# Turning the feed-forward weights once and scaling the turned pieces, in a modulated attention and feed-forward block

## The edit

The plain weights are transposed once, in slots 7 to 10, into the PSUM bank; ScalarE copies them one slot later into the buffer Wb, after the query weights in it have been used. From batch 2 on GpSimd multiplies the turned pieces Wb by gb_bc, a row of gb broadcast to 128 partitions, and writes them over Wd; this is a tensor_tensor in place of a tensor_scalar, and stands in GpSimd's order after the even groups in place of the odd ones. The row is loaded for each batch from 2 to 7 by a DMA of 256 KB. ScalarE forms WH from the scaled piece in SBUF and then copies the piece into the PSUM bank, from where VectorE subtracts as before, now waiting for that copy. TensorE no longer transposes weights in slots 11 to 54 and 56 to 59; batches 0 and 1 are as before. The head's plain WH and WL come from Wb. Left out below are hunks that only merge semaphores: sb_out and c_out become one (the two loads that follow now wait for both stores), and c_heads becomes a count of g_rows.

```diff
@@ -33,7 +33,10 @@
     return 56 + k if b == B else 8 * b - 5 + k
 
 
+
+
 FOLDS = {fold_slot(b, k): (b, k) for b in range(1, B + 1) for k in range(NC)}
+PLAIN = {7 + k: k for k in range(NC)}
 
 
 def build(nc, x, xh, WqT, WkT, WvT, WoT, bo, lna, BDs, rows, columns, masks, w, cT, wmod, ident, out):
...
@@ -68,6 +71,7 @@
         sb_bc = sb("sb_bc", [P, 2, D])
 
         TA = sb("TA", [P, NC, COLUMNS, B])
+        gb_bc = sb("gb_bc", [P, D])
 
         s32 = sb("s32", [P, 2, NB * HALF])
         bn = sb("bn", [P, 6])
...
@@ -128,7 +132,6 @@
         bo_bc, gate_tmp = att[:], odd[:]
         Wfirst = [Wb[:, n, :] for n in range(NC)]
         Wsecond = [odd[:], att[:], sq[:, 0, :], sq[:, 1, :]]
-        Wscaled = Wfirst
         Wplain = [Wd[:, n, :] for n in range(NC)]
         gate_sign = sb("gate_sign", [P, NC * B])
         cTs = sb("cTs", [P, NC, B])
...
@@ -147,6 +150,10 @@
             return a.rearrange("p (n b) -> p n b", b=B)
 
         sign, size = by_column(gate_sign[:]), by_column(own[:, 352:384])
+
+
+        def turned(b, k):
+            return Wb[:, k, :] if b == B else Wd[:, k, :]
 
         def mods(i):
             return by_column((bb, ps[:, W_BANK, :])[i][:, 0:32])
...
@@ -273,13 +281,12 @@
             sp.dma_start(BD[:], BDs).then_inc(bd_in, 16)
             load_x(4)
             sp.wait_ge(rows_cp, 4)
-            sp.dma_start(mod_dram[SB], sb_rows).then_inc(sb_out, 16)
+            sp.dma_start(mod_dram[SB], sb_rows).then_inc(cs_out, 16)
             sp.wait_ge(wt_mm, NC)
             sp.dma_start(Wb[:], chunked(WqT)).then_inc(wq_in, 16)
-            sp.dma_start(mod_dram[C], c_rows_all).then_inc(c_out, 16)
-            sp.wait_ge(sb_out, 16)
+            sp.dma_start(mod_dram[C], c_rows_all).then_inc(cs_out, 16)
+            sp.wait_ge(cs_out, 32)
             mod_row(sb_bc[:, 1, :], 1, SB, sb_in[1])
-            sp.wait_ge(c_out, 16)
             mod_row(c_bc[:, 1, :], 1, C, c_in[1])
             sp.wait_ge(mod_mm, 1)
             sp.dma_start(Wv[:], chunked(WvT)).then_inc(wv_in, 16)
...
@@ -298,6 +305,13 @@
                     mod_row(sb_bc[:, b % 2, :], b, SB, sb_in[b % 2])
                 if 1 <= t and t + 5 < GROUPS:
                     load_x(t + 5)
+                if t % 2 == 1 and t + 3 < GROUPS:
+                    b = (t + 3) // 2
+                    if b == 2:
+                        sp.wait_ge(columns_out, 16)
+                    else:
+                        sp.wait_ge(wscaled, NC * b)
+                    mod_row(gb_bc[:], b, GB, gb_in)
                 if t == 11:
                     sp.wait_ge(lg_mm, 4 * ITERS)
                     sp.dma_start(Wo[:], chunked(WoT)).then_inc(wo_in, 16)
...
@@ -380,13 +394,16 @@
                 if b == 0:
                     pool.wait_ge(wd_done, c1 // HALF)
                     pool.wait_ge(gb_col, 1)
-                elif b == 2:
-                    pool.wait_ge(q_mm, 1)
-                elif b > 2:
-                    pool.wait_ge(wt_mm, NC * b)
                 for c in range(c0, c1):
                     nc.gpsimd.tensor_scalar(dst[c], Wd[:, c, :], TA[:, c, GB, b:b + 1], 1.0,
                                             ALU.mult, ALU.mult).then_inc(wscaled, 1)
+
+            def scale_turned(b):
+                pool.wait_ge(gb_in, 16 * (b - 1))
+                pool.wait_ge(plain_cp, NC)
+                pool.wait_ge(wt_low, NC * b)
+                for k in range(NC):
+                    nc.gpsimd.tensor_tensor(turned(b, k), Wb[:, k, :], gb_bc[:], ALU.mult).then_inc(wscaled, 1)
 
 
             def centre_diagonals():
...
@@ -409,8 +426,8 @@
                 modulate(g)
                 if g - 1 > FILLING:
                     from_grid(g - 1)
-                if g % 2 == 1 and 3 <= g < GROUPS - 1:
-                    scale_weights((g + 1) // 2, Wscaled)
+                if g % 2 == 0 and g >= 4:
+                    scale_turned(g // 2)
                 if g + 3 < GROUPS:
                     sum_by_dma(g + 3)
                 if g == 1:
...
@@ -441,10 +458,25 @@
                 A.activation(XH[:, n % 2, :], ps[:, XT_BANK + n % 2, :], ACT.Identity).then_inc(xh_done, 1)
 
             def weight_high(b, k, bank):
-                if k == 0 and b >= 2:
-                    act.wait_ge(y_done, 8 * (b - 1))
+                if b >= 2:
+                    if k == 0:
+                        act.wait_ge(y_done, 8 * (b - 1))
+                    if b < B:
+                        act.wait_ge(wscaled, NC * b + k + 1)
+                    else:
+                        act.wait_ge(plain_cp, NC)
+                    A.activation(WH[:, b % 2, k, :], turned(b, k), ACT.Identity).then_inc(wt_high, 1)
+                    act.wait_ge(wt_low, NC * b + k)
+                    A.copy(ps[:, bank, :], turned(b, k)).then_inc(w_copied, 1)
+                    return
                 act.wait_ge(wt_mm, NC * b + k + 1)
                 A.activation(WH[:, b % 2, k, :], ps[:, bank, :], ACT.Identity).then_inc(wt_high, 1)
+
+            def keep_plain(k):
+                act.wait_ge(wt_mm, NC * 2 + k + 1)
+
+                act.wait_ge(q_mm, 1)
+                A.copy(Wb[:, k, :], ps[:, W_BANK, :]).then_inc(plain_cp, 1)
 
             def normalise(g, h):
                 if h == 0:
...
@@ -576,6 +608,8 @@
                     high_part(q + 1)
                 if q - 1 in FOLDS:
                     weight_high(*FOLDS[q - 1], W_BANK)
+                if q - 1 in PLAIN:
+                    keep_plain(PLAIN[q - 1])
                 if q == 0:
                     deviations(1, 1)
                     for h in range(2):
...
@@ -628,12 +662,18 @@
                     m = TR(dst[:, k * P:(k + 1) * P], src[:, k * P:(k + 1) * P], idf[:])
                 m.then_inc(signal, 1)
 
+
             def weight_turn(b, k, bank):
-                if b < B:
+                if b < 2:
                     pe.wait_ge(wscaled, NC * (b + 1))
-                if b > 0:
-                    pe.wait_ge(wt_low, NC * b + k)
-                src = Wfirst if b == 0 else Wsecond if b == 1 else Wscaled if b < B else Wplain
+                if b == 1:
+                    pe.wait_ge(wt_low, NC + k)
+                if b == 2:
+                    if k == 0:
+                        pe.wait_ge(wt_low, NC * 2)
+                    else:
+                        pe.wait_ge(plain_cp, k)
+                src = (Wfirst, Wsecond, Wplain)[b]
                 for c in range(NC):
                     m = TR(ps[:, bank, c * P:(c + 1) * P], src[c][:, k * P:(k + 1) * P], idf[:])
                 m.then_inc(wt_mm, 1)
...
@@ -839,8 +879,10 @@
                 head_work(q)
                 if q == 3:
                     pe.wait_ge(hs_sa, 1)
-                if q in FOLDS:
+                if q in FOLDS and FOLDS[q][0] == 1:
                     weight_turn(*FOLDS[q], W_BANK)
+                if q in PLAIN:
+                    weight_turn(2, PLAIN[q], W_BANK)
 
         @block.vector
         def _(dve):
...
@@ -1119,6 +1161,8 @@
                 if k == 0 and b >= 2:
                     dve.wait_ge(y_done, 8 * (b - 1))
                 dve.wait_ge(wt_high, NC * b + k + 1)
+                if b >= 2:
+                    dve.wait_ge(w_copied, NC * (b - 2) + k + 1)
                 TT(WL[:, b % 2, k, :], ps[:, bank, :], WH[:, b % 2, k, :].bitcast(F32),
                    ALU.subtract).then_inc(wt_low, 1)
 
```

More of the change, by code:

```diff
@@ L176, in build @@
         (ga_mm, c_mm, s_mm, rows_mm, rows_cp, gate_mm, v_row, c_rows, s_rows, gb_col, rows_turned, columns_cp,
-         columns_out, sb_out, c_out, g_rows, u_first, h_first, c_heads, xd1_done, s32_done) = (
+         columns_out, cs_out, g_rows, u_first, h_first, xd1_done, s32_done) = (
             sem(n) for n in (
                 "ga_mm", "c_mm", "s_mm", "rows_mm", "rows_cp", "gate_mm", "v_row", "c_rows", "s_rows", "gb_col",
-                "rows_turned", "columns_cp", "columns_out", "sb_out", "c_out", "g_rows", "u_first",
-                "h_first", "c_heads", "xd1_done", "s32_done"))
-        bd_done, hs_sa, bdm_done = sem("bd_done"), sem("hs_sa"), sem("bdm_done")
+                "rows_turned", "columns_cp", "columns_out", "cs_out", "g_rows", "u_first",
+                "h_first", "xd1_done", "s32_done"))
+        bd_done, hs_sa, bdm_done, gb_in, plain_cp, w_copied = (
+            sem(n) for n in ("bd_done", "hs_sa", "bdm_done", "gb_in", "plain_cp", "w_copied"))
         (exp_c, silu_done, mod_mm, wd_done, wscaled, wt_mm,
@@ L700, in product @@
                 if n == 0:
-                    pe.wait_ge(g_rows, 3)
+                    pe.wait_ge(g_rows, 4)
                 M(bank, pick[:, b:b + 1].to_broadcast([P, P]), G[:], start=False, stop=True).then_inc(y_done, 1)
@@ L788, in head_work @@
                 if q == 0:
-                    pe.wait_ge(c_heads, 1)
+                    pe.wait_ge(g_rows, 2)
                     pe.wait_ge(wt_low, NC)
@@ L931, in gate_bias_rows @@
                 W_.tensor_copy(G[0:B, :], row).then_inc(g_rows, 1)
```

(6 more changed lines are left out.)

## The program it belongs to

```python
# x (8, 1024, 512), c (8, 512), wmod (512, 3072), weight (512, 512), bias (512,)
mod = (_silu(L0_c) @ L0_wmod).reshape(L0_c.shape[0], 6, 1, -1)
sa, ca, ga, sb, cb, gb = (mod[:, 0], mod[:, 1], mod[:, 2], mod[:, 3], mod[:, 4], mod[:, 5])
ga = (2 * (ga >= 0) - 1) * jnp.maximum(jnp.abs(ga), 0.25)
gb = (2 * (gb >= 0) - 1) * jnp.maximum(jnp.abs(gb), 0.25)
h = _layernorm(x, axis=-1) * (1 + ca) + sa
x = x + ga * attention(h, ...)     # three rounds; only the first 16 tokens of a batch and
                                   # 16 of 32 channels of a head attend, the rest gives bo
h = _layernorm(x, axis=-1) * (1 + cb) + sb

# the feed-forward part: both operands are rounded, in blocks of 32 along the
# contraction, to the grid of a 6-bit float and scaled back
def _mx_quantize(t, eps=1e-30):
    rows, K = t.shape
    blocks = t.reshape(rows, K // BLOCK_SIZE, BLOCK_SIZE)
    scales = jnp.maximum(jnp.max(jnp.abs(blocks), axis=-1) / FP6_E2M3_MAX, eps)
    q = _nearest_on_grid(blocks / scales[..., None], _GRID)
    return (q, scales)
xd = (xq * xs[..., None]).reshape(x2.shape)
wd = (wq * ws[..., None]).reshape(w2.shape)
ffn = xd @ wd.T + bias
x = x + gb * ffn                   # gb: one row of 512 for each of the 8 batches
```

## Where the time went without the edit

| what | value |
|---|---|
| median time | 368.61 us |
| the profiled execution, its own time | 368.72 us |
| the profiled execution, span | 366.9 us |
| TensorE (PE) busy | 324.2 us, 88% |
| VectorE (DVE) busy | 285.1 us, 78% |
| ScalarE (ACT) busy | 223.2 us, 61% |
| GpSimd (POOL) busy | 219.7 us, 60% |
| chain that ended last | PE 43%, DVE 28%, ACT 10%, issue 8%, DMA 4%, POOL 3% |
| scaling one weight chunk on GpSimd (L388), 28 of them | 687 ns each |
| high part of a tile on ScalarE (L441) | 590 ns each |
| adding the result on VectorE (L1170) | 680 ns each |

### One profiled run, no edit

How to read it: one execution, slowest core, us unless ns; L and a number is a source line. 1 busy time by engine, 2 the same in 40 slices (tenths; PEclk the granted TensorE clock), 3 DMA queues, 4 the chain that set the end, 5 groups by cost and what they waited for, 6 DMA issues and landing times.

```text
span 366.9 us, 6399 instructions
## 1 busy us (share of the span) xinstructions
PE 324.2 (88%) x2322; PEld 247.8 (68%) x2322; DVE 285.1 (78%) x499; ACT 223.2 (61%) x505; POOL 219.7 (60%) x139
## 2 busy tenths in 40 slices
PE   3887498787999799989999998979999989995894
PEld 1213365576888686777888677768887877784783
DVE  5894977948568995799888589797877989699732
ACT  3257566583975967785978498847695875221210
POOL 2064838078995878479959694968686767402000
PEclk9999699989999999999999999999999999998999
DMA  7998999971788829795879488947772972020122
GB/s 197 403 356 299 344 223 261 313 234 46 178 236 136 196 100 211 192 163 184 186 215 210 137 192 210 200 145 136 267 155 86 228 169 116 1 108 8 71 102 86
DMA packets 22934, 66.95 MB, mean 182 GB/s; under 512 B 2371, under 2 KB 2500, under 8 KB 18934
## 3 DMA queue, kind: packets, MB, share of 16 engines
q1 hardware_dynamic: 15360, 51.83, 42.1%
q0 software_dynamic: 7392, 14.68, 25.2%
q10 hardware_dynamic: 150, 0.02, 0.1%
HBM read 49.39 MB, written 17.14 MB: 181 GB/s over the span
## 4 chain that ended last, share of the span: by engine, by line
PE 43%; DVE 28%; ACT 10%; issue 8%; DMA 4%; POOL 3%; SPq 2%; DVEq 0%; ACTq 0%; POOLq 0%
PE ps L694 8%; PE ps L695 8%; PE ps L699 7%; PE ps L677 5%; DMA X<-in_wmod 4%; DVE XL L1115 4%; DVE amax L1137 4%; DVE Q L1156 3%; ACT U L458 3%; DVE WL L1122 3%; DVE DD L1163 3%; PE ps L638 2%; DVE X L1170 2%; ACT XH L441 2%; PE ps L611 2%
## 5 line engine op out<-in xcount | busy, mean ns | idle before, releaser
L694 PE MATMUL ps<-WH,XH 128*128 128x512 f32 x256 | 108.4, 423 | 1.3 <-DVE X L1170 0.6
L695 PE MATMUL ps<-WL,XH 128*128 128x512 f32 x256 | 102.3, 399 | 0.0
L369 POOL TENSOR_TENSOR U<-U,c_bc 128x1024 f32<-128x1024 f32 x31 | 75.7, 2443 | 30.8 <-ACT U L458 30.6
L441 ACT ACTIVATE XH<-ps 128x512 fp32r<-128x512 f32 x64 | 37.7, 590 | 75.4 <-PE ps L677 75.2
L1115 DVE TENSOR_TENSOR XL<-ps,XH 128x512 fp32r<-128x512 f32 x64 | 43.9, 686 | 47.8 <-ACT XH L441 47.6
L376 POOL TENSOR_TENSOR U<-U,sb_bc 128x1024 f32<-128x1024 f32 x31 | 74.3, 2396 | 4.5 <-POOL U L369 0.2
L699 PE MATMUL ps<-WH,XL 128*128 128x512 f32 x256 | 68.6, 390 | 0.0
L458 ACT ACTIVATE U<-X,nmr,rstd 128x512 f32<-128x512 f32 x64 | 48.3, 808 | 30.2 <-DVE nmr L1130 27.0
L694 PEld LDWEIGHTS ps<-WH,XH 128*128 128x128 f32 x256 | 49.5, 193 | 10.9 <-issue 1.1
L695 PEld LDWEIGHTS ps<-WL,XH 128*128 128x128 f32 x256 | 49.7, 194 | 8.7
L699 PEld LDWEIGHTS ps<-WH,XL 128*128 128x128 f32 x256 | 48.3, 189 | 10.6
(11 more groups left out here) (218 smaller groups left out, 437.0 us busy)
## 6 DMA issues: line engine op xcount, KB each, us to landing
X<-in_x SPq DMA_DIRECT2D x16, 1024.0 KB, 7.2
out<-X SPq DMA_DIRECT2D x15, 1024.0 KB, 6.2
X<-mod_scratch POOLq DMA_DIRECT2D x14, 1024.0 KB, 12.8
X<-in_wmod SPq DMA_DIRECT2D x2, 1024.0 KB, 14.6
sb_bc<-mod_scratch SPq DMA_DIRECT2D x7, 256.0 KB, 11.7
c_bc<-mod_scratch SPq DMA_DIRECT2D x7, 256.0 KB, 10.7
X<-in_wmod SPq DMA_DIRECT2D x2, 512.0 KB, 4.8
Wd<-in_w SPq DMA_DIRECT2D x1, 1024.0 KB, 10.7
```

Source lines behind the costliest of these rows:

```text
L369: nc.gpsimd.tensor_tensor(a, a, spread(c_bc[:, b % 2, :]), ALU.mult).then_inc(u_done, 2 if g == 0 else 1)
L694: M(bank, XH[:, n % 2, r], WH[:, b % 2, k, :], start=k == 0, stop=False)
L695: M(bank, XH[:, n % 2, r], WL[:, b % 2, k, :], start=False, stop=False)
```

## On the chip

New time over old: 0.9745, so faster.

The changed kernel takes 360.38 us (median of four runs, 358.41 to 365.75) against 368.84 us in the same comparison, a ratio of 0.9745 with a 95% interval of 0.9697 to 0.9793: about 9.4 us faster, or 2.5%. The ratio leaves out executions in a slower state, more than 1.5% above the fastest of their kernel, such as the one of 365.75 us, and so it shows more than the two medians do. The forecast was 363.0 us in a range of 355 to 371.

What follows compares the result with a forecast made beforehand. TensorE was taken to set the pace mid-run, with VectorE close behind. Of about 15 us taken from TensorE (10.3 turns, perhaps 5 waits), ScalarE and VectorE return more than half, leaving 5 to 6: 363.0 us, range 355 to 371.

Steps and rivals of the forecast that it cites:

- TensorE sets the pace in the middle: 220 to 260 us: TensorE busy 36.03 of 40 us; 24 turned pieces fewer in batches 2 to 7, 0.43 us each, save 10.3 us.
- The wait of the turns for VectorE: Batches 2 to 7: most of the turns' wait for VectorE's low part goes, 3.3 us in 160 us, perhaps 5 us.
- ScalarE and VectorE give back more than half: Weight slots: ScalarE's added copies and VectorE's later low parts return more than half of about 15 us taken from TensorE.
- The fear: 28 slots: ScalarE's extra waits and copy delay the next tile's high part, about 0.6 us each, 17 against 15, about 371 us.
- The plain pieces only move: Four plain weight pieces move from the end to slots 7 to 10, worth nothing in sum.
- GpSimd costs nothing: GpSimd's row-wise product: 1.23 us for 0.69, 2.2 us more per batch, in a place where it waits 4.29 us anyway.

## Afterwards

### Why the prediction was right, and which step of it missed

**The main cause.** (A slot is the work of one tile. A turn is the transposition of one weight piece by TensorE, after which ScalarE takes the piece's high part and VectorE its low part.) The kernel got 2.5% faster (ratio 0.9745, 0.9697 to 0.9793) because TensorE no longer transposes 28 weight pieces in the slots from 11 on, and that has two parts, which came out about equal. With four idle transposes put back into each of these 28 slots and nothing else, the ratio to the kernel before was 0.9893, 5.5 us of the gain gone; with only TensorE's wait for VectorE's low part of the previous piece put back, 0.9874, 4.8 us gone; with both, 1.0044, 11.0 us gone, the whole gain and 1.6 us more. Each single part is uncertain by about 3 us, the two together by 2.2: the runs show that the two make up the gain, but not that they are equal.

**TensorE sets the pace in the middle: right, but only about half of its time counts.** The forecast read this from a stretch in which TensorE was busy 36 of 40 us and VectorE 34, and counted each piece at its full distance to TensorE's next work, 0.43 us, 10.3 us for 24. The distance itself was right: quiet slots shrank by 0.41 to 0.45 us. But 28 pieces of 0.43 us, put back alone, cost 5.5 us and not 12.0, and cutting each turn of the kernel before to one transpose of four took off 8.7 us of TensorE's time and gave 4.1 us. In other slots the freed time runs into a wait for VectorE, which is nearly as full: the changed kernel's products wait 5.1 us for VectorE's addition of a result, where the kernel before waited 0.6, and with one transpose in four the slots that had a wait for the low part stayed as long as they were (6.32 us for 6.33 in slot 13).

**The wait of the turns for VectorE: right in kind and about right in size.** The forecast took 5 us for it in six batches, from 3.3 us in the stretch it looked at. The trace of the kernel before has 6.3 us of it in those six batches and 4.9 more in the turns of the plain pieces near the end, which the forecast left out; a further 2.4 us, in batch 1, stay. Put back alone in all 28 slots it costs 4.8 us. It comes from the single PSUM bank: the next piece may not be written until the last has been read, and in order behind that stands TensorE's next tile. No run gave the turns a second bank, so what that would have been worth is open. The Trainium skill, in "PSUM — Partial Sum Buffer", section "PSUM bank collisions raise a hardware error", says that TensorE and VectorE must not use one bank in the same quadrant (32 of the 128 partitions) at the same time, whatever the columns, so the wait could not simply be left out; no run here shows a collision.

**ScalarE and VectorE give back more than half: this step failed.** The forecast took 15 us off TensorE (10.3 of turns and 5 of waits) and let 9 to 10 come back through the copies and the later low parts. The taken side was 11.0 us (both parts put back together), and everything that the change adds cost 1.6 us (0.3 to 3.0), the copies, GpSimd's slower scaling and the four early turns included. The step reckoned each low part up to 0.6 us later, but VectorE waited only 3.5 us for the copies in 28 slots, 0.13 us each; in the timeline ScalarE's copy started at 193.23 us, while VectorE was at the tile's own low part until 193.60. With the copies cut to one column the time was 1.6 us lower, within the measurement's uncertainty, and most of what the additions cost can be the four early turns, which lengthen their slots by 1.7 us. The two errors, 4 us too much taken and 8 us too much given back, partly cancel, and left a forecast gain of 5 to 6 us where 9.4 came; that the forecast time, 363.0 us, came so near 360.4 is in part luck. The fear was not baseless: with a second copy of the same size, and VectorE waiting for it, the kernel took 7.9 us more. So the first copy seems to have used up most of the room that there was.

**The plain pieces only move: right.** Tile by tile, the slots of the four early turns took 1.75 us more and those of the four late ones 2.07 us less.

**GpSimd costs nothing: right as far as the trace shows.** A piece takes it 1300 ns for 687, against an estimate of 1.23 us; its busy time went from 219.7 to 234.0 us, and ScalarE waits for a scaled piece in no row of the trace.

**A loss that was not forecast.** The one large loss of the changed kernel's profiled execution, 3.3 us in slot 41, was not in the forecast at all. TensorE waited for ScalarE's square of the head's queries, whose place in ScalarE's order is behind a normalisation that itself waited 4.16 us for VectorE, and two microseconds after the wait the granted clock fell to half. The copies are not what made the wait: with them cut to one column it was 1.50 us long; why it arose is open. The row of the wait, and the stretches behind it (busy time and instructions of TensorE, of its weight loads, of VectorE, ScalarE and GpSimd, then the granted clock, DMA share and GB/s):

```profile
250.07 1.05 PE L778 MATMUL ps<-col,sq 128*128 128x4 f32 x8 [1.51 <-ACT sq L526]
```

```profile
251.00:253.00 2.00, 2.00 (x12) 1.74 (x12) 1.32 (x2) 2.00 (x6) 2.00 (x2) 0.84 1.00 412
253.00:255.80 2.80, 2.80 (x8) 2.12 (x8) 2.09 (x3) 2.22 (x8) 2.66 (x2) 0.50 0.75 171
255.80:260.00 4.20, 4.20 (x24) 3.50 (x23) 4.17 (x9) 2.54 (x7) 4.20 (x3) 1.00 0.84 270
```

### What to carry to other kernels

A small piece of work in the stream of an in-order engine costs its own time and also the wait that its buffer imposes; with one buffer for a chain of pieces the wait can be worth as much as the work, and it is found by reading that line's releasers over the whole run, not one stretch. Where two engines are nearly equally full, do not count the whole time taken off one of them: here about half came out, 5.5 of 12.0 us and 4.1 of 8.7. Room on a third engine can be used up abruptly: here some 16 us of copies could not be told from free, and the next 16 cost 7.9.

### What the runs showed of the hardware that I had not expected

A short stop of TensorE can cost more than its length. With the changed kernel's TensorE made to wait again for the low parts, and no turns, it stood for 2.47 us in slot 13, and then worked at a granted clock of 0.55, near the 1.2 GHz level, for three microseconds (the clock fell while it still stood: 0.77 from 123 to 124 us, 0.50 from 124 to 125), while the kernel before, after a wait of 2.29 us at the same place, stayed at 1.00 (the two rows, the kernel with the wait first, then the kernel before):

```profile
124.00:127.30 3.30, 3.29 (x11) 2.80 (x12) 3.16 (x9) 3.30 (x8) 3.16 (x2) 0.55 1.09 244
```

```profile
124.00:127.30 3.30, 3.30 (x20) 2.85 (x19) 3.27 (x8) 3.27 (x10) 3.30 (x2) 1.00 0.58 233
```

In the same 3.3 us one ran 11 matmuls and the other 20, the four short ones of its turn among them, and the slot took 7.49 us against 6.33. In the same way the 1.51 us wait of slot 41 was followed by the half clock in the changed kernel and, at the same length, by none in the changed kernel with the copy cut to one column, where that slot took 6.03 us in place of 7.60. The Trainium skill, in "TensorE: Matmul & The Clock Gate", Part 1, says that a monitor sets the clock by how busy the array has been of late, and that the moment at which the clock rises varies from run to run. What varied here was whether it fell at all: slots with like waits were 1.2 to 1.6 us longer in one trace than in another. So differences of one or two microseconds between two single traces are not evidence on their own, and the sizes above are taken from the timed ratios.

ScalarE writes a piece of 128x512 from SBUF into PSUM in 585 ns and into SBUF (rounded for the matmul) in 621 ns. The Trainium skill, in "ScalarE: Activation LUTs", section "Step-by-step: what each stage is for", says that ScalarE writes to PSUM faster than to SBUF, and the trace agrees, by 36 ns. Operation and number format differ too between the two rows; out of PSUM into SBUF the same two differ by 8 ns (587 ns rounded, 579 ns copied), so some 28 ns are left for the destination.
